# Reordering the overlapped stages of an FFN and a WKV layer: additions, GELUs and fc groups around the last WKV block

## What was changed

Four things are moved, the arithmetic stays. On VectorE the additions of pr groups 4 to 7 of the first half follow WKV blocks 0, 2, 4 and 6 instead of 1, 3, 5 and 7. On ScalarE GELUs 16 to 18 come ahead of the last reciprocal (with a table load before them and one after), 19 to 21 behind it, the rest behind the statistics. On TensorE fc groups 16 to 21 come ahead of WO, 22 behind it, 23 to 31 behind the last statistics. And fc groups 24 and 25 take their banks from ring L instead of F.

```diff
+FC_IN_L = (("fc", 24), ("fc", 25))
...
+    def ring_of(kind, *key):
+
+        if kind in ("comp", "lora") or kind in ("fc", "pr") and key[0] > 0 and (kind, key[1]) not in FC_IN_L:
+            return F
+        return L
...
-            ring = L if t == 0 else F
+            ring = ring_of("fc", t, f)
             b = bank(ring, "fc", t, f)
...
                 prs(0, 4 + m // 2, 5 + m // 2)
-            fcs(16, 20)
+            fcs(16, 22)
             for m in range(KT):
                 wo(v, m)
                 if m >= 2:
                     stat("l4", v, m - 2)
-            fcs(20, 21)
+            fcs(22, 23)
             stat("l4", v, 6)
             stat("l4", v, 7)
-            fcs(21, 32)
+            fcs(23, 32)
             for m in range(KT):
                 last(v, m)
...
     def bank_of(kind, *key):
-        ring = F if kind in ("comp", "lora") or kind in ("fc", "pr") and key[0] > 0 else L
-        return ps(ring.bank[(kind,) + key])
+        return ps(ring_of(kind, *key).bank[(kind,) + key])
...
                 wkv(v, m)
                 if m > 0:
                     rwkv(v, m - 1)
-                if m % 2 == 1:
+                if m % 2 == 0:
                     pr_adds(0, 4 + m // 2, 5 + m // 2)
...
                 if m >= 1:
                     recip(v, m - 1)
+            gelus(16, 19)
+            act_set(LNEXP)
             recip(v, KT - 1)
-            gelus(16, 20)
+            gelus(19, 22)
             for kk in range(KT):
                 sw.wait_ge(*X3.at(v, kk))
                 stat("l4", v, kk, X[v][:, kk, :])
             row_a("l4", v)
             row_b("l4", v)
-            gelus(20, 32)
+            gelus(22, 32)
             act_set(GELU)
```

## The computation

```python
# layer 0
x = x + minGRU(layernorm(x))            # gates, scan over time, layernorm of h, + its input
def ffn0(x):
    h = x @ fake_quant(W_fc).T + b_fc + 2 * (x @ A_fc.T) @ B_fc.T        # 1024 -> 4096: "fc"
    h = gelu(h)
    return h @ fake_quant(W_proj).T + b_proj + 2 * (h @ A_proj.T) @ B_proj.T   # 4096 -> 1024: "pr"
x = x + ffn0(layernorm(x))
# layer 1
def rwkv(x):                            # xk, xv, xr: mixes of x with the token before
    k, v, sr = xk @ Wk.T, xv @ Wv.T, sigmoid(xr @ Wr.T)
    wkv_t = (a + e^(u + k_t) v_t) / (b + e^(u + k_t))   # a, b: decayed running sums over time
    return (sr * wkv) @ Wo.T            # "WO"
x = x + rwkv(layernorm(x))
x = x + tanh(layernorm(x) @ W @ A1 @ A2 + bias)         # the three matrices are multiplied once: "last"
```

## The kernel as it stood

| what | value |
|---|---|
| time of three runs | 1438.64, 1537.36, 1546.89 us (median 1537.36) |
| the profiled execution's own time | 1448.7 us |
| its span on the slowest core (core 5) | 1447.7 us |
| spans of all cores | 1422.7 to 1447.7 us |
| mean granted TensorE clock of core 5 | 0.880 |
| busy: TensorE, VectorE, ScalarE | 1101.2 us (76%), 927.8 us (64%), 608.6 us (42%) |
| chain that ended last, by engine | PE 46%, DVE 25%, issue 11%, DMA 11%, ACT 6% |

### One profiled run, no edit

The page is one execution under the profiler, slowest core; times in us unless marked ns, Lnnn a source line. Parts: engine busy times, 40 slices in busy tenths (PEclk is TensorE's granted clock), DMA queues, the critical chain, the costliest instruction groups (busy, mean ns, idle before and its releaser), DMA issues.

```text
span 1447.7 us, 15277 instructions; the slowest of 8 cores (1422.7 to 1447.7 us)
## 1 busy us (share of the span) xinstructions
PE 1101.2 (76%) x4612; PEld 450.2 (31%) x4612; DVE 927.8 (64%) x1356; ACT 608.6 (42%) x928; POOL 20.7 (1%) x34
## 2 busy tenths in 40 slices
PE   2666768249758698779998998997999979953855
PEld 0222323013213233224443433443444433421322
DVE  4398657778587777755794317794329794247964
ACT  3344435345563255416244424244434345320433
POOL 1000000000000000000010000000000000000000
PEclk8788989578888899779999999998999989985978
DMA  8795663675524659543589997451445432410411
GB/s 154 178 204 189 173 194 102 188 239 173 187 85 131 190 176 247 194 174 117 131 144 181 169 182 271 153 187 61 145 166 190 146 138 77 165 58 22 145 59 58
DMA packets 49407, 222.30 MB, mean 154 GB/s; under 512 B 4400, under 2 KB 10672, under 8 KB 36528
## 3 DMA queue, kind: packets, MB, share of 16 engines
q1 hardware_dynamic: 37360, 184.63, 39.1%
q0 software_dynamic: 11968, 36.70, 15.0%
HBM read 219.22 MB, written 38.80 MB: 178 GB/s over the span
## 4 chain that ended last, share of the span: by engine, by line
PE 46%; DVE 25%; issue 11%; DMA 11%; ACT 6%; DVEq 1%; SPq 0%; POOL 0%; ACTq 0%; POOLq 0%
PE PS L470 11%; PE PS L454 10%; PE PS L496 5%; PE PS L508 4%; PE PS L520 4%; PE PS L405 3%; DMA QB<-WQ 3%; DMA FP<-QD 3%; PE PS L381 2%; PE PS L386 2%; DVE ALF L853 2%; DMA WHB<-WH 2%; ACT SQQ L1015 2%; DMA W1B<-W1T 2%; ACT SQC L1014 2%
## 5 line engine op out<-in xcount | busy, mean ns | idle before, releaser
L454 PE MATMUL PS<-XF,FP 128*128 128x512 bf16 x1024 | 254.0, 408 | 45.4 <-DVE X L781 26.3
L470 PE MATMUL PS<-HM,FP 128*128 128x512 bf16 x1024 | 238.6, 391 | 3.6 <-DVE FP L772 2.8
L454 PEld LDWEIGHTS PS<-XF,FP 128*128 128x128 bf16 x1024 | 103.3, 103 | 187.9 <-issue 88.2
L1095 ACT ACTIVATE HM<-PS,SM,QS 128x512 bf16<-128x512 f32 x128 | 97.3, 777 | 134.4 <-PE PS L454 133.9
L1014 ACT ACTIVATE SQC<-X 128x512 bf16<-128x512 f32 x124 | 77.2, 622 | 181.1 <-DVE X L781 70.4
L470 PEld LDWEIGHTS PS<-HM,FP 128*128 128x128 bf16 x1024 | 101.7, 100 | 133.0 <-issue 20.8
L366 PE MATMUL PS<-SQC,ONES 128*128 128x512 bf16 x160 | 66.9, 418 | 70.5 <-ACT SQQ L1015 59.4
L781 DVE SCALAR_TENSOR_TENSOR X<-PS,QS,X 128x512 f32<-128x512 f32 x64 | 47.4, 747 | 103.3 <-PE PS L470 103.3
L772 DVE SCALAR_TENSOR_TENSOR FP<-QB,PS 128x512 bf16<-128x512 f32 x128 | 82.2, 683 | 44.7 <-PE PS L437 32.2
L496 PE MATMUL PS<-XK,LW 128*128 128x512 bf16 x256 | 62.1, 387 | 43.7 <-DVE XR L809 43.7
L734 DVE TENSOR_REDUCE MX<-MB 128x1 f32<-128x1024 f32 x64 | 75.0, 1209 | 27.0 <-DMA MB<-WQ 26.8
(11 more groups left out here) (119 smaller groups left out, 1472.5 us busy)
## 6 DMA issues: line engine op xcount, KB each, us to landing
FP<-QD SPq DMA_DIRECT2D x48, 1024.0 KB, 5.6
MB<-WQ SPq DMA_DIRECT2D x64, 512.0 KB, 5.8
QB<-WQ SPq DMA_DIRECT2D x64, 512.0 KB, 5.8
LW<-KVRD SPq DMA_DIRECT2D x24, 768.0 KB, 5.2
QD<-FP SPq DMA_DIRECT2D x16, 1024.0 KB, 5.7
X<-XT SPq DMA_DIRECT2D x8, 1024.0 KB, 11.3
LW<-WCD SPq DMA_DIRECT2D x8, 1024.0 KB, 5.4
YT<-X POOLq DMA_DIRECT2D x8, 1024.0 KB, 4.2
```

Source lines behind the costliest of these rows:

```text
L454: ins = te.matmul(b, w[:, kk, fs], XF[:, kk, :], start=(kk == 0), stop=(kk == KT - 1))
L470: ins = te.matmul(b, w[:, kk, os_], HM[:, kk, :], start=(kk == 0), stop=(kk == 15))
L1095: se.activation(HM[:, f % 16, :], bank_of("fc", t, f), AF.Gelu, bias=SM[:, 88 + f:89 + f], scale=QS[:, 0:1]).then_inc(HMD.mark(t, f), 1)
```

## Forecast, written ahead of the run

The prediction took TensorE's stops in stages 1 to 3 of the second layer as the bound; 10.4 us each in stages 2 and 3 plus 5 in stage 1, 26 us from 1438.64, gave 1413 us, range 1396 to 1512.

## Timing with the edit

The edit saved 1.7% of the run time.

The changed kernel took 1416.31 us, the median of six runs (1413.11 to 1518.51), beside 1440.88 us for the kernel before in six runs (1436.44 to 1546.89). The ratio is 0.9833, with a 95% interval of 0.9812 to 0.9853. So the change is a gain clear of its interval, but of less than 2%. The profiled execution took 1415.07 us.

The account below looks back on a forecast made before the run.

Parts of the forecast that it names:

- The first stop: TensorE ahead of WO, behind VectorE's last addition: the earlier addition and GELUs let WO begin near 989 instead of 992.39, 3 us.
- The second stop: TensorE after WO, waiting for a GELU without a free fc bank: two groups in L's banks cover its 2.72 us.
- slow restart: TensorE after the GELU wait: 72 matmuls took 17.39 us against 16.3 at the full rate, 1.1 us to be saved.
- Table loads: ScalarE, ahead of the last reciprocal: two more loads just fit before the last denominator is ready.
- One stage: Saving in an overlapped stage of the second layer: 3 + 3.6 + 2.7 + 1.1 = 10.4 us, kept whole in stages 2 and 3.
- Stage 1: Second layer: the gain runs into full DMA queues, where weight loads release TensorE; 5 us was left to it.
- The sum: Whole kernel: 10.4 us in each of stages 2 and 3 and 5 in stage 1, total 26 us.
- The other side: Sixth fc group and last reciprocal wait for GELU 18 and table loads; WO 2.5 us later per stage, 1446 us; slower: 0.06.

## Looking back

### Why the prediction was right

The prediction said 1413 us; measured were 1416.31 us. It had 26 us of saving and the kernel saved 24.6. The main cause is the one that it named: TensorE stood still twice in each overlapped stage, once behind VectorE's addition of the last pr group of the first half (9.93 us in stage 2) and once behind a GELU (2.78 us in stage 2), and it started at about half speed after each. The change fills most of both stops with work that was waiting. In stage 2 that is 206.5 us before and 194.65 after, in stage 3 203.0 and 191.5: 23.4 of the 24.6 us come from these two stages. The second stop of the kernel before, in stage 2:

```profile
1017.78 17.39 PE L454 MATMUL PS<-XF,FP 128*128 128x512 bf16 x72 [2.78 <-ACT HM L1095]
```

The chances fit less well than the number. The prediction gave 0.60 to faster by over 2% and 0.34 to within 2%, though its own 1413 us is only 1.8% under its 1438.64; the kernel came out 1.7% faster, which was the case with the smaller chance. And the range, 1396 to 1512 us, is so wide above that it tests little: what can be judged is the sum.

What the parts do was shown by taking them back one at a time:

- The first stop. The prediction had WO start 3 us sooner, with two more fc groups done by then. Measured: 3.8 us sooner, counted from the first k matmul of stage 2 (74.4 to 70.6). It takes the addition and the GELUs together. With the additions alone put back, that stretch took 78.0 us; with the GELUs alone put back, 78.6 us. Both are longer than before the change, because six fc groups instead of four then stand ahead of WO and wait. Counted from the first k matmul to the first matmul of "last", stage 2 took 117.0 us before, 105.1 after, and 112.5 and 113.1 with the one or the other put back: with either missing, about 4 of the 12 us are left, no more than the banks are worth.
- The second stop. The prediction had 3.6 us for the two groups that now stand ahead of WO, 2.7 for the stop and 1.1 for its slow restart, 7.4 in all. Measured: 8.1 us from the first WO matmul to "last" (42.6 to 34.5). With the two fc groups put back into the ring of three banks alone, 4.6 us of it came back (4.4 as the mean of the cores), so stop and restart are more than the 3.8 us forecast; the restart was the term set too small (1.9 us: 72 matmuls in 17.39 us, where the changed kernel takes 15.49). The prediction had taken the full rate from a row of 16 matmuls in 3.62 us, and the end of such a row overlaps the start of the next.
- Table loads. The prediction had the two more in a stage just fit; the last reciprocal still waits 0.79 us for its denominator after them, so they cost nothing.
- One stage. 10.4 us forecast, 11.9 and 11.5 measured.
- Stage 1. The prediction left it 5 us, because full DMA queues would take the rest. It kept 0.6 us (210.8 to 210.2). The direction was right and the size was not, since the 5 us was a guess between nothing and all. The cause was only half named, too: not the full DMA engines alone, but three weight loads for the next tile that stand in front of an fc weight load in SP's queue, at a time when two casts (transfers that convert the k, v, r and WO weights for the later stages) fill the DMA engines. With these three loads moved behind three fc loads, stage 1 fell to 194.0 us and the kernel to 0.9718 of before; the same move without the change gave 203.5 us and 0.9942. With the casts cut to about a fifth and the loads left in place, stage 1 fell to 190.0 us.
- The sum. 2 x 10.4 + 5 = 26 came near 11.9 + 11.5 + 0.6 = 24 by luck in part: the two errors, 2.6 us too little and 4.4 too much, partly took each other back.
- The other side. The strongest way to a slower kernel was that GELU 18 and the table loads would hold up the last reciprocal and WO. They do just that when the addition is left in its old place: the reciprocal then starts 7 us after its denominator is there. The moved addition is what prevents it.

The fc load that ends TensorE's long stop shows best why stage 1 gave its time back: in the kernel before it landed 188.7 us after the first k matmul of stage 1, in the changed one 188.8 us, though it was issued at 169.8 and at 153.7 us by the same count. Issued 16 us sooner on these two cores (12.8 us as means of the eight), it came no sooner. With the three loads behind it, it landed at 171.3 us, as the mean of the cores. The Trainium skill, "DMA: Bandwidth & Descriptors", section "Queues, rings and completion order", says that a DMA engine takes turns between its queues and takes the descriptors of one queue in their order; the trace agrees so far, in that this load of 1 MB landed after 35.12 us behind the three loads and beside a cast, where the median of the 16 fc loads between 680 and 890 us is 16.4 us.

SP's own wait for the cast is not what makes the stop. In the core that was read it is 6.7 us, but on cores 1, 5 and 7 the cast was done before SP asked and it waited nothing for it, and there TensorE's stop is still 14.26, 15.59 and 15.65 us (18.66 to 20.88 us on the four cores with a wait of 6 to 8 us). What stays open is how the 4 to 5 us between these groups divide between the wait and the later end of their casts.

### What to carry to other kernels

A stop is filled only when every engine on the way to it moves: here the earlier addition and the earlier GELUs brought 7 to 8 us of a stage together, and with either one missing that gain was gone; banks that are free at the right time were worth another 4.4 to 4.6 us. Before a saving is summed over stages, ask in each stage what fixes its end: where a stage takes as long in kernels that do its first half in unlike times (stage 1: 210.2 to 211.6 us in four kernels that needed 100.5 to 109.4 us up to "last"), its end is set elsewhere. And where one queue serves several streams, a load that is not needed for long must not stand in front of one that is needed next: moving three of them gave 14 us more (1416.31 to 1402.67 us).

### What the runs showed of the hardware

A change of ScalarE's table cost little more than its load in the changed kernel: from the end of an exponential at 970.25 us to the first GELU at 971.57 are 1.32 us, with a load of 1.28. The Trainium skill, "ScalarE: Activation LUTs", section "What ACT_TABLE_LOAD costs", gives the same 1283 ns for the load but about 2.66 us for the whole switch, with a drain; the trace doesn't agree with the latter here. By an estimate from the page's figure, the two switches ahead of the last reciprocal would have taken some 2.7 us more, and it had 0.79 us to spare.

The granted clock fell after a short stop, not in it. In stage 2 of the changed kernel TensorE stood still for 3.06 us at a granted clock of 1.00, ran six matmuls in 1.47 us, near the full rate, and was then granted 0.51, the lower of its two levels (1.2 GHz), while it was busy without a break (start:end, length, PE, PEld, DVE, ACT, POOL, clock, DMA share, GB/s):

```profile
967.20:970.20 3.00, 0.00 (x0) 0.01 (x1) 2.81 (x7) 1.21 (x2) 0.00 (x0) 1.00 0.43 180
970.20:972.20 2.00, 1.76 (x7) 0.72 (x8) 1.90 (x5) 1.97 (x3) 0.00 (x0) 0.83 0.00 0
972.20:975.00 2.80, 2.80 (x8) 0.90 (x8) 2.62 (x6) 2.76 (x4) 0.00 (x0) 0.51 0.00 0
975.00:978.80 3.80, 3.80 (x19) 1.74 (x18) 1.97 (x3) 2.91 (x4) 0.00 (x0) 1.00 0.52 175
```

So the 3 us that are left of the first stop cost about 1.4 us more in slow matmuls, an estimate (2.8 us at half speed). It did not fall after every such stop: in the kernel with the three loads moved, six of the eight cores went on at the full clock after the same stop of 3.06 us in stage 2 (granted 1.00 from 946.2 to 953.6 us on core 0), and there WO began 69.5 us after the first k matmul instead of 70.6. By that comparison the fall cost 1.1 us.
